# A CIN recommendation tower: the first tile's shifting transfers shared between two DMA-issuing queues

## The diff under test

For tile 0 alone, SyncE issues the shifting transfers q = 0 and 2 of slabs 0 to 3 and the one of slab 4; ScalarE, right behind its copy to `x_rep`, issues q = 1 and 3 of slabs 0 to 3. All other tiles are as before. `due(tile)` is false for tile 0 only.

```diff
             def shift(tile):
 
+                mine = range(Q) if due(tile) else range(0, Q, 2)
                 sp.wait_ge(s_x_rep, tile + 1)
                 for j in range(J - 1):
                     if due(tile):
                         sp.wait_ge(s_z1, J * (tile - 1) + j + 1)
-                    for q in range(Q):
+                    for q in mine:
                         k = Q * j + q
                         sp.dma_start(rolled[F * q:F * (q + 1), j], x_rep[k:k + F]).then_inc(
                             s_rolled[j], 16)
...
                 nc.scalar.activation(x_rep[:], bank_of(par, X_T, "x_t")[:],
                                      ACT.Copy).then_inc(s_x_rep, 1)
+
+            def shift_first():
+
+                act.wait_ge(s_x_rep, 1)
+                for j in range(J - 1):
+                    for q in range(1, Q, 2):
+                        k = Q * j + q
+                        nc.scalar.dma_start(rolled[F * q:F * (q + 1), j], x_rep[k:k + F]).then_inc(
+                            s_rolled[j], 16)
...
                         for tile, _, par in layer1_work(pair, p, s, X_REP):
                             copy_x(tile, par)
+                            if not due(tile):
+                                shift_first()
```

## The computation

```python
e = jnp.stack([tbl_0[ids[:, 0]], tbl_1[ids[:, 1]], ..., tbl_31[ids[:, 31]]], axis=1)  # 512 x 32 x 32
x0 = prev = e
outs = []
for W in (filter_0, filter_1):        # (1, 32*32, 128) and (1, 32*128, 128)
    z = jnp.einsum('bhd,bmd->bhmd', x0, prev)
    z = z.reshape(b, h * m, d)
    cur = jax.nn.relu(jnp.einsum('bpd,pn->bnd', z, W[0]))
    prev = cur
    outs.append(cur)
z = jnp.sum(jnp.concatenate(outs, axis=1), axis=-1)
h = jnp.concatenate([z, dense_ctx], axis=1)
h = jnp.maximum(h @ W_top1 + b_top1, 0.0)
h = jnp.maximum(h @ W_top2 + b_top2, 0.0)
y = h @ W_top3
```

## The kernel as it stood

| | |
|---|---|
| median of 3 runs | 977.8 us (976.78 to 979.1) |
| the profiled execution | 979.53 us, its span 977.3 us |
| TensorE matmul busy | 903.6 us, 92% of the span |
| VectorE, ScalarE, GpSimd busy | 770.2, 640.6 and 758.5 us |
| chain that ended last | PE 82%, DVE 8%, issue 4%, POOL 3%, SPq 1%, DMA 1% |

### Profiler output for the unedited kernel

The page is one execution under the profiler, slowest core; times in us unless marked ns, Lnnn a source line. Parts: engine busy times, 40 slices in busy tenths (PEclk is TensorE's granted clock), DMA queues, the critical chain, the costliest instruction groups (busy, mean ns, idle before and its releaser), DMA issues.

```text
span 977.3 us, 18038 instructions
## 1 busy us (share of the span) xinstructions
PE 903.6 (92%) x3574; PEld 657.5 (67%) x3574; DVE 770.2 (79%) x2356; ACT 640.6 (66%) x2191; POOL 758.5 (78%) x421
## 2 busy tenths in 40 slices
PE   0049999999999999999999999999999999999998
PEld 0017777777777777777677777777776777777674
DVE  4026988888888888888878888888978898887993
ACT  2016677677777677777677677767776667677573
POOL 7677877677788889888888888888876767767671
PEclk9989999999999999999999999999999999999999
DMA  5032112111111112222211112212111111111000
GB/s 179 12 88 58 43 41 52 52 51 51 44 42 41 40 48 54 53 54 53 53 32 41 40 50 53 54 53 54 44 39 33 39 50 51 51 51 47 5 1 1
DMA packets 34421, 46.33 MB, mean 47 GB/s; under 512 B 11393, under 2 KB 14209, under 8 KB 34274
## 3 DMA queue, kind: packets, MB, share of 16 engines
q1 hardware_dynamic: 30306, 44.02, 16.3%
q0 software_dynamic: 4096, 2.11, 1.6%
HBM read 6.23 MB, written 0.00 MB: 6 GB/s over the span
## 4 chain that ended last, share of the span: by engine, by line
PE 82%; DVE 8%; issue 4%; POOL 3%; SPq 1%; DMA 1%; DVEq 0%; ACT 0%; POOLq 0%
PE bank L684 22%; PE bank L686 22%; PE bank L685 22%; PE acc L671 14%; DVE acc_v L552 4%; POOL rows L306 3%; DVE z L515 2%; PE bank L662 2%; SPq L283 1%; PE bank L744 1%; DVE sum_v L249 0%; DVE sum L249 0%; DMA rolled<-x_rep 0%; DVE sums L617 0%; PE bank L739 0%
## 5 line engine op out<-in xcount | busy, mean ns | idle before, releaser
L334 POOL TENSOR_TENSOR acc_p<-acc_p,terms 128x1024 f32<-128x1024 f32 x223 | 550.4, 2468 | 155.6 <-ACT terms L451 152.7
L552 DVE SCALAR_TENSOR_TENSOR acc_v<-bank,scale,acc_v 128x128 f32<-128x128 f32 x1984 | 534.8, 340 | 129.7 <-PE bank L686 129.3
L451 ACT ACTIVATE terms<-bank,scale 128x128 f32<-128x128 f32 x1792 | 488.1, 383 | 205.4 <-PE bank L686 195.9
L684 PE MATMUL bank<-w_hi,cur_hi 128*128 128x512 f32 x1024 | 471.0, 460 | 3.0 <-DVE acc_v L552 3.0
L686 PE MATMUL bank<-w_hi,cur_lo 128*128 128x512 f32 x1024 | 406.1, 397 | 0.0
L685 PE MATMUL bank<-w_lo,cur_hi 128*128 128x512 f32 x1024 | 405.3, 396 | 0.0
L684 PEld LDWEIGHTS bank<-w_hi,cur_hi 128*128 128x128 f32 x1024 | 193.2, 189 | 86.9 <-DVE acc_v L552 39.0
L685 PEld LDWEIGHTS bank<-w_lo,cur_hi 128*128 128x128 f32 x1024 | 193.8, 189 | 76.2 <-issue 37.4
L686 PEld LDWEIGHTS bank<-w_hi,cur_lo 128*128 128x128 f32 x1024 | 193.2, 189 | 46.8
L671 PE MATMUL acc<-z,w 128*128 128x512 f32 x320 | 170.7, 616 | 19.6 <-DVE z L515 14.4
L515 DVE TENSOR_TENSOR z<-rolled,x_rep 128x512 f32<-128x512 f32 x160 | 142.1, 889 | 47.2 <-DMA rolled<-x_rep 45.3
(11 more groups left out here) (53 smaller groups left out, 177.1 us busy)
## 6 DMA issues: line engine op xcount, KB each, us to landing
rolled<-x_rep SPq DMA_DIRECT2D x512, 64.0 KB, 2.0
rolled<-x_rep SPq DMA_DIRECT2D x32, 192.0 KB, 2.5
w<-in_w SPq DMA_DIRECT2D x1, 2048.0 KB, 8.9
rows<-in_tbl,ids_sb POOLq DMA_INDIRECT x64, 2.5
w_top_sb<-in_w_top SPq DMA_DIRECT2D x2, 512.0 KB, 9.4
next_rows<-in_tbl,next_ids POOLq DMA_INDIRECT x64, 2.6
w<-in_w_forth SPq DMA_DIRECT2D x1, 320.0 KB, 3.7
w_back<-in_w_back SPq DMA_DIRECT2D x1, 320.0 KB, 4.2
```

The lines of the kernel that those rows point to most:

```text
L334: nc.gpsimd.tensor_tensor(acc4_p[:, par], acc4_p[:, par], terms[:, place], ALU.add).then_inc(s_added_p, 1)
L451: last = nc.scalar.activation(dest[:, c, hh], bank[:, N2 * hh:N2 * (hh + 1)], ACT.Copy, scale=scale[:, par, h, d:d + 1])
L552: nc.vector.scalar_tensor_tensor(out=total, in0=src, scalar=x_h, in1=total, op0=ALU.mult, op1=ALU.add).then_inc(s_added_v, 1)
L684: nc.tensor.matmul(bank[:], hi, w2_hi[:, g], start=True, stop=False)
```

## Measured

New time over old: 0.9973, so close to no change.

| | before | changed |
|---|---|---|
| median, 11 runs each | 978.21 us (976.21 to 979.14) | 975.48 us (974.39 to 976.01) |
| the profiled execution, its span | 979.53, 977.3 us | 974.5, 972.3 us |

The ratio is 0.9973, 95% interval 0.9964 to 0.9982: faster by 2.7 us, where 4.4 had been forecast. The two profiled executions differ by more, 5.0 us; 1.4 us of that lies ahead of the change, as the first copy to `x_rep` starts at 49.64 us before and at 48.27 after. So what follows is counted from that copy.

A forecast was written before the change was run, and what follows sets the result against it. Prediction: TensorE bounds the kernel once the second layer runs (busy 595.92 of 600 us), after a serial start without overlap. 5.0 us less issuing, minus 0.6 for matmuls and landings, gives 4.4, so 973.4 us, range 971.8 to 975.8.

The forecast's parts named there:

- That the serial start bounds the kernel and a shorter start moves the rest: Before the second layer nothing overlaps; every microsecond taken from the serial start moves all the rest forward by as much.
- That the two queues don't hinder each other: Tile 0's shifting transfers: two queues issue 8 each, ending about 5.0 us earlier if neither hinders the other.
- the rival of one shared limit: Tile 0's 16 transfers take as long as before, limited in issuing or DMA engines: 978.3 us; within 0.2% 0.10.
- 5.0 us less issuing, with landings longer by some tenths: Tile 0's transfers: last issue ends about 5.0 us earlier; DMA engines go from 0.41 to some 0.8 busy, landings grow tenths.
- Layer-1 matmuls that no longer fit between the products, a gain of 3.3 to 5.0 us at tile 1's transposes and 4.4 as the sum: Ahead of tile 1's transposes: slabs come every 1.26 us, slow matmuls take 2.07, so the gain is 3.3 to 5.0 us.
- ScalarE's copy to `staged` delayed behind its eight issues, at no cost: Tile 1's 1.06 us copy moves from 50.14 to about 55.3, ends near 56.4 before the transposes want it, costing nothing.
- Tile 1's own shifting and everything behind it stay as they are and only move: From tile 1's shifting on, the work was claimed to stay unchanged and only move earlier; no separate size given.

## Looking back

### Why the forecast had the direction right and the size too large

The main cause of the outcome: sharing tile 0's 16 shifting transfers between two queues let the product of slab 3 start 8.8 to 8.9 us after the copy to `x_rep` instead of 12.7, and the second layer start 4.2 to 5.4 us earlier (19.48 and 18.31 us after the copy in two traces, 23.66 before). Of that, 1.3 to 1.7 us were given back by tile 4, to TensorE's lower clock and to GpSimd's adds. The forecast was 973.4 us with a range of 971.8 to 975.8; 975.48 us came out, inside the range at its slow end, with a gain of 2.7 us where 4.4 was forecast.

- **That the serial start bounds the kernel and a shorter start moves the rest:** right in the main. Every tile behind the fourth takes the same time in both kernels (812.8 us to the end of the second layer).
- **That the two queues don't hinder each other:** right for the issuing. Both issued at once, SyncE its eight in 5.01 us and ScalarE its eight in 5.34. So the rival of one shared limit, with no gain, falls.
- **5.0 us less issuing, with landings longer by some tenths:** this term was mis-sized. Issuing fell from 10.07 to 5.34 us, since ScalarE's eight take a little longer. And with the DMA engines 0.71 busy instead of about 0.4, slab 3 was there 2.90 us after the last issue of slabs 0 to 3 ended instead of 2.02, and the transfer of slab 4 landed after 3.4 us instead of 2.6. The product of slab 3 came 3.86 us earlier, not 5.0. With ScalarE issuing only 4 of the 16 it came 3.08 us earlier. The Trainium skill, "DMA: Bandwidth & Descriptors", section "Issuing engines are not separate DMA queues", says that DMAs started by different engines run on the same 16 DMA engines and interleave, so that a second issuer saves only issue time. The traces agree: issue time halved, and the last transfers landed later. Here the issuing was the larger part, 10.07 us against 2.59 for the last landing, and so worth sharing.
- **Layer-1 matmuls that no longer fit between the products, a gain of 3.3 to 5.0 us at tile 1's transposes and 4.4 as the sum:** right, and dependent on the execution: the transposes came 4.76 and 3.73 us earlier. That 4.4 lies between them is partly luck: from the product of slab 3 to the transposes it took 2.61 us before the change, and 1.71 and 2.84 in the two traces after it, so the matmuls added 0.90 us to the transfers' 3.86 in one and took 0.23 from 3.96 in the other. Where the matmuls ran slowly (6.49 us for eight), they set the transposes to 11.60 us after the copy; where some ran fast (5.47 us), to 10.57. With 4 transfers moved, slab 3 was 0.9 us later than in the repeated run of the changed kernel, yet the transposes were not (11.47 us) and the median was the same, 975.21 us.
- **ScalarE's copy to `staged` delayed behind its eight issues, at no cost:** right. It began at 54.34 us, ended at 55.42, and the transposes that need it came at 58.84.
- **"Tile 1's own shifting and everything behind it stay as they are and only move":** this step failed, in two ways.
  - *The clock.* In the 5.2 to 5.4 us in which TensorE had no work ahead of the second layer, its granted clock fell to 0.50. It came back 3.0 us after the first second-layer matmul before the change, and 4.1 and about 5 us after it in two traces of the changed kernel; each such microsecond costs nearly half, as a matmul takes 0.43 us instead of 0.235. The stretch up to tile 2's transposes grew from 15.60 to 16.08 and 16.53 us. With 33 extra matmuls in TensorE's gaps and nothing else, the kernel before took 974.85 us instead of 977.53, this stretch fell to 14.19 us and the clock stayed at 1.00. So the start's clock alone is worth about as much as the whole change. The Trainium skill, "TensorE: Matmul & The Clock Gate", section "Part 1: The HAM clock gate (the "warmup" mystery)", says that the throttled state is the default and activity releases it; the kernel before with extra matmuls agrees. The changed kernel with 27 of them doesn't settle it: its clock fell at 67.2 us, with the second layer begun. Why it fell there and not in the kernel before stays open, as does why it comes back later in the changed kernel.
  - *GpSimd.* Its run of 26 early gathers is not moved by the change and ends at 80.2 us as before, while ScalarE's terms now come some 6 us earlier. Before, GpSimd waited 3.11 us for them; now it is behind and adds back to back, while VectorE has products and sums to do. In one trace a product took 3.40 us instead of 0.68 and a sum 1.98 instead of 0.42, and the steps to tiles 3 and 4 grew by 1.20 us together; in another the slow product took 1.54 us and they grew by 0.42. With 5 of the gathers moved to tiles 2 and 3 the growth was gone (54.55 against 54.54 us) and the changed kernel took 973.68 us, 1.5 less than beside it without that edit. The intervals of the two overlap, and only 0.41 us of this lies in these steps in the traces, so what the adds cost in time is known by the steps alone. The Trainium skill, "SBUF — State Buffer", section "Who interferes with whom", says that VectorE and GpSimd share one pair of ports under an exclusive lock. The product of 3.40 us agrees in that it ended 0.56 us after the add that ran from 80.31 to 82.72; but it began 0.43 us ahead of that add, so which of the two held the ports first is not shown.

The sum for the changed kernel's second trace: 3.73 us to tile 1's transposes and 0.45 to the second layer, less 0.93 for the clock and 0.42 for the adds, 2.83 us; the medians moved by 2.7 and 3.1.

### What to carry to other kernels

Halving the issue time of a burst doesn't halve the time to its last landing: count the landing of the last transfer at the doubled rate, and then ask whether the engine behind it can take its input at the new pace. When a serial start gets shorter, look at whoever does not move with it: an engine that had slack because it waited for the start can fall behind and collide with a neighbour. In a start full of waits, the clock of TensorE is a term of its own, and cheap filler matmuls in its gaps can be worth as much as a shorter wait: they were in the kernel before (2.7 us), while in the changed one the clock fell in spite of them.

### What the runs showed of the hardware that was not expected

- In the first microseconds of work the profile's granted clock says 1.00 while matmuls run at the slow pace: 12 of the extra matmuls took 5.08 us, 0.42 each, in a stretch whose clock column is 1.00, and a layer-1 pair took 2.07 us at 55.30 in the same way. The duration tells the level, the column did not.
- The same kernel gave transposes 10.57 and 11.60 us after the copy to `x_rep` in two executions, with the products at 8.86 and 8.76: only the pace of TensorE differed (eight layer-1 matmuls in 5.47 and 6.49 us).
- The first copy to `x_rep`, behind 32 gathers, started anywhere from 48.1 to 49.6 us in eight traces in which nothing ahead of it was changed, apart from filler behind it. Two profiled executions alone would have put the gain at 5.0 us.
